# All reciprocal square roots of a fused attention and feed-forward layer move to GpSimd

### What does this kernel compute?

```python
def _rms_norm(t, w):                       # q and k, per head of 8 features
    var = jnp.mean(t * t, axis=-1, keepdims=True)
    return t * jax.lax.rsqrt(var + EPS) * w
...
y = xf + ffn_out
mu = y.mean(axis=-1, keepdims=True)
var = ((y - mu) ** 2).mean(axis=-1, keepdims=True)
y = (y - mu) / jnp.sqrt(var + EPS_LN) * norm_gamma + norm_beta
...
x = x + attention(layernorm(x), ...)
x = x + feed_forward(layernorm(x), ...)
```

### What does the change do?

The logarithm, the exponential and the Newton step go. GpSimd adds the epsilon with one operation and raises to the power -0.5 with a second, with a semaphore between them. For the heads the factor 1/8 of the mean is left out of the power and folded into the rotation weights. ScalarE no longer needs logarithms: it uses a table set that holds both exponential and tangent, and some table loads go. The hardware loop over batches 2 to 4 is written out on all engines.

```diff
         def over_batches(eng, body):
-            for b in range(2):
-                body(b)
-            with eng.Fori(2, B - 3) as b:
-                body(b)
-            for b in range(B - 3, B):
+            for b in range(B):
                 body(b)
...
# ScalarE
-                nc.scalar.preload_act_table_set("natural_log_exp_and_others")
-            def tanh_tables():
                 nc.scalar.preload_act_table_set("exp_and_others")
-            def rsqrt_start(out, tmp, in_, scale, eps, log_sem, done_sem, i):
-                nc.scalar.activation(tmp, in_, ACT.Ln, bias=eps, scale=scale).then_inc(log_sem, 1)
-                act.wait_ge(log_sem, i + 1)
-                nc.scalar.activation(out, tmp, ACT.Exp, scale=-0.5).then_inc(done_sem, 1)
...
                     if (k, s) == (B - 2, 18):
                         tanh(0)
-                        exp_tables()
...
# VectorE
-            def refine(v_in, scale, eps, r, buf, nw, i):
-                ncv.tensor_scalar(buf[:, 2, :], v_in, scale, eps, ALU.mult, ALU.add)
-                ncv.tensor_tensor(buf[:, 3, :], r, r, ALU.mult).then_inc(nw, 1)
-                dve.wait_ge(nw, 3 * i + 1)
-                ncv.scalar_tensor_tensor(buf[:, 2, :], buf[:, 2, :], -0.5, buf[:, 3, :], ALU.mult, ALU.mult)\
-                   .then_inc(nw, 1)
-                dve.wait_ge(nw, 3 * i + 2)
-                return ncv.scalar_tensor_tensor(buf[:, 4, :], buf[:, 2, :], 1.5, r, ALU.add, ALU.mult)\
-                    .then_inc(nw, 1)
...
             def head_norm(i):
-                dve.wait_ge(rq0, i + 1)
...
-                refine(rr[:, 0, :], 1.0 / HD, EPS_RMS, rr[:, 1, :], rr, nwq, i)
-                dve.wait_ge(nwq, 3 * i + 3)
+                dve.wait_ge(rq0, 2 * i + 2)
...
# GpSimd
+            def rsqrt(out, in_, eps, sem, i):
+                ncg.tensor_scalar(out, in_, 1.0, eps, ALU.mult, ALU.add).then_inc(sem, 1)
+                pool.wait_ge(sem, 2 * i + 1)
+                ncg.tensor_tensor(out, out, half[:, :].broadcast_to(list(out.shape)), ALU.pow).then_inc(sem, 1)
+            def heads_rsqrt(i):
+                pool.wait_ge(ss_done, 2 * i + 2)
+                if later(i, 1):
+                    pool.wait_ge(zn_done, i)
+                rsqrt(rr[:, 1, :], rr[:, 0, :], HD * EPS_RMS, rq0, i)
...
                 if k >= 1:
+                    norm2_rsqrt(b - 1)
+                if k < B - 3:
+                    norm1_rsqrt(b + 3)
+                if k >= 1:
                     store_xf(b - 1)
                 if k == B - 1:
                     spline_out(1, 0)
+                    norm3_rsqrt(0)
+                if k < B - 2:
+                    heads_rsqrt(b + 2)
                 if k < B - 1:
                     values(b + 1, 1)
```

More of the change, by code:

```diff
@@ L145, in build @@
         mv = sb("mv", [P, TT, 2])
-        lnr = sb("lnr", [P, 6, TT])
+        lnr = sb("lnr", [P, TT])
         xn = sb("xn", [P, TT, D])
@@ L150, in build @@
         sq = sb("sq", [P, TT, 2 * D])
-        rr = sb("rr", [P, 6, TT * 2 * H])
+        half = sb("half", [P, 1])
+        rr = sb("rr", [P, 2, TT * 2 * H])
         zn = sb("zn", [P, TT, 2 * D])
@@ L167, in build @@
         mvb = sb("mvb", [P, TT, 2])
-        lnrb = sb("lnrb", [P, 6, TT])
+        lnrb = sb("lnrb", [P, TT])
         xf1 = sb("xf1", [P, TT, D])
@@ L200, in build @@
         mvc = sb("mvc", [P, NT, 2])
-        lnrc = sb("lnrc", [P, 6, NT])
+        lnrc = sb("lnrc", [P, NT])
         psS = psum("psS", [P, 2, SW])
@@ L211, in build @@
         (const_in, w_in, x0_in, x1_in, xr_in, out_done, scr_done,
-         wsc_ready, rope_ready, zeros_ready,
-         stat1, mv1, ln1, r01, nw1, xn_ready, t1_done, xnT_done, z_done, z_copied, sq_done,
-         ss_done, lnq, rq0, nwq, rq_done, zn_done, rope_a, rope_b, qkr_done,
+         wsc_ready, rope_ready, zeros_ready, half_ready,
+         stat1, mv1, r01, xn_ready, t1_done, xnT_done, z_done, z_copied, sq_done,
+         ss_done, rq0, zn_done, rope_a, rope_b, qkr_done,
          kt_done, p1_done, rest_done, p2_done, parts_done,
@@ L217, in build @@
          op_done, onT_done, pr_done, x1_done,
-         stat2, mv2, ln2, r02, nw2, xf1_ready, xf_stored, xt_done, xfT_done, sc_done, sc_copied,
+         stat2, mv2, r02, xf1_ready, xf_stored, xt_done, xfT_done, sc_done, sc_copied,
          beyond_ready, smax_ready, smax_read, nmax_step, nmax_ready, shift_ps, shift_ready, shift_in,
@@ L221, in build @@
          ex_done, gate_step, u7_ready, line_step, line_ready, sel_ready, hot_ready, hot_done, hotT_ready, got_done, got_copied, hid_ready, gelu_done, prod_ready, comp_ready, tanh_done,
-         stat3, mv3, ln3, r03, nw3, yn_ready, centred, beta_in, out_ready, last_ready) = [sem(n) for n in (
+         stat3, mv3, r03, yn_ready, centred, beta_in, out_ready, last_ready) = [sem(n) for n in (
             "const_in w_in x0_in x1_in xr_in out_done scr_done "
-            "wsc_ready rope_ready zeros_ready "
-            "stat1 mv1 ln1 r01 nw1 xn_ready t1_done xnT_done z_done z_copied sq_done "
-            "ss_done lnq rq0 nwq rq_done zn_done rope_a rope_b qkr_done "
+            "wsc_ready rope_ready zeros_ready half_ready "
+            "stat1 mv1 r01 xn_ready t1_done xnT_done z_done z_copied sq_done "
+            "ss_done rq0 zn_done rope_a rope_b qkr_done "
             "kt_done p1_done rest_done p2_done parts_done "
@@ L229, in build @@
             "op_done onT_done pr_done x1_done "
-            "stat2 mv2 ln2 r02 nw2 xf1_ready xf_stored xt_done xfT_done sc_done sc_copied "
+            "stat2 mv2 r02 xf1_ready xf_stored xt_done xfT_done sc_done sc_copied "
             "beyond_ready smax_ready smax_read nmax_step nmax_ready shift_ps shift_ready shift_in "
@@ L234, in build @@
             "got_done got_copied hid_ready gelu_done prod_ready comp_ready tanh_done "
-            "stat3 mv3 ln3 r03 nw3 yn_ready centred beta_in out_ready last_ready").split()]
+            "stat3 mv3 r03 yn_ready centred beta_in out_ready last_ready").split()]
         stack_in = [sem(f"stack_in{j}") for j in range(NQ)]
@@ L251, in build @@
         ident = const[:, C_ID:C_ID + P]
-        eps_ln = const[:, C_EPS:C_EPS + 1]
-        eps_rms = const[:, C_EPS + 1:C_EPS + 2]
         block = ctx.enter_context(nc.Block())
         def over_batches(eng, body):
-            for b in range(2):
-                body(b)
-            with eng.Fori(2, B - 3) as b:
-                body(b)
-            for b in range(B - 3, B):
+            for b in range(B):
                 body(b)
@@ L704, in tanh @@
                 nc.scalar.activation(comp[:, :, c], comp[:, :, c], ACT.Tanh).then_inc(tanh_done, 1)
[L706 to L709, removed]
             def load_shift(b, j):
@@ L731, in body @@
                             copy_projected(b + 2, (s - 3) // 2)
[L732 to L735, removed]
                     if k >= 2:
@@ L743, in body @@
                             copy_heads(b - 1)
-                        if s == 7:
-                            norm2(b - 1)
                         if s == 11:
@@ L757, in body @@
                         tanh(0)
-                        exp_tables()
-                    if (k, s) == (B - 1, 9):
-                        last_norm(0)
                     if (k, s) == (B - 1, 14):
                         gelu(1)
-                        tanh_tables()
+                        exp_tables()
             def last_ones():
@@ L770, in last_ones @@
                 gate_exp(i - 1, 1)
-                exp_tables()
-                norm2(i)
-                last_norm(1)
                 copy_router(i)
@@ L779, in last_ones @@
                 gelu(2)
-                tanh_tables()
+                exp_tables()
                 gate_exp(i, 1)
                 tanh(2)
-                exp_tables()
-                last_norm(2)
                 copy_hot(i)
@@ L787, in last_ones @@
                 copy_got(i, 1, psC)
[L788 to L792, removed]
             for t in range(TT):
                 copy_projected(0, t)
-            norm_heads(0)
             for t in range(TT):
                 copy_projected(1, t)
-            norm_heads(1)
-            norm1(2)
             def main(exact):
@@ L871, in prepare_rotation @@
                 dve.wait_ge(w_in, 7 * 16)
-                ncv.tensor_scalar(wsq[:, 0], vec[:, V_QW:V_QW + HD], SCALE, None, ALU.mult)
-                prep(ncv.tensor_copy(wsq[:, 1], vec[:, V_KW:V_KW + HD]))
+                ncv.tensor_scalar(wsq[:, 0], vec[:, V_QW:V_QW + HD], SCALE * HD ** 0.5, None, ALU.mult)
+                prep(ncv.tensor_scalar(wsq[:, 1], vec[:, V_KW:V_KW + HD], HD ** 0.5, None, ALU.mult))
                 cos = const[:, C_COS:C_COS + TT * HD].rearrange("p (t d) -> p t d", t=TT)
@@ L919, in norm1 @@
             def norm1(i):
-                dve.wait_ge(r01, i + 1)
-                refine(mv[:, :, 1], 1.0, EPS_LN, lnr[:, 1, :], lnr, nw1, i)
-                dve.wait_ge(nw1, 3 * i + 3)
+                dve.wait_ge(r01, 2 * i + 2)
```

(71 more changed lines are left out.)

### What did one profiled run look like?

The page is one execution under the profiler, slowest core; times in us unless marked ns, Lnnn a source line. Parts: engine busy times, 40 slices in busy tenths (PEclk is TensorE's granted clock), DMA queues, the critical chain, the costliest instruction groups (busy, mean ns, idle before and its releaser), DMA issues.

```text
span 415.6 us, 7543 instructions
## 1 busy us (share of the span) xinstructions
PE 279.1 (67%) x2416; PEld 129.6 (31%) x2416; DVE 333.3 (80%) x957; ACT 225.7 (54%) x353; POOL 162.2 (39%) x166
## 2 busy tenths in 40 slices
PE   0631289789769987998798799957978684060010
PEld 0230123244334443444344344523433243040010
DVE  4778753865989789898988977889469878989987
ACT  1302078848755875686487568765796582014000
POOL 8123410330345143316505341657125342734640
PEclk9958559989997998999999889989898995555555
DMA  7205451224205211511431061142110000000311
GB/s 203 74 1 192 120 187 43 74 93 138 60 18 182 85 41 35 193 38 38 151 96 55 3 225 40 39 151 77 40 39 2 0 2 1 0 0 2 101 51 50
DMA packets 33826, 30.57 MB, mean 74 GB/s; under 512 B 3456, under 2 KB 31744, under 8 KB 33792
## 3 DMA queue, kind: packets, MB, share of 16 engines
q1 hardware_dynamic: 33792, 30.15, 23.4%
HBM read 15.46 MB, written 14.68 MB: 73 GB/s over the span
## 4 chain that ended last, share of the span: by engine, by line
DVE 44%; PE 29%; issue 13%; ACT 6%; POOL 5%; DMA 1%; DVEq 0%; SPq 0%; ACTq 0%; POOLq 0%
PE psO L468 8%; PE psS L437 5%; PE psA L388 4%; PE psC L370 4%; ACT pt L664 3%; PE psA L370 3%; DVE qkr L974 2%; DVE cell L1089 2%; POOL sq L1376 2%; DVE cell L1092 2%; DVE step L1086 2%; DVE sq L942 2%; PE psC L488 2%; DVE zn L960 2%; DVE oT L1023 2%
## 5 line engine op out<-in xcount | busy, mean ns | idle before, releaser
L664 ACT ACTIVATE pt<-psS 128x1024 f32<-128x1024 f32 x160 | 160.9, 1023 | 67.0 <-PE psS L451 66.0
L468 PE MATMUL psO<-pt,vaug 128*32 128x512 f32 (+3 forms) x1024 | 101.7, 472 | 0.0
L437 PE MATMUL psS<-stq,stk 51*128 51x256 bf16 (+3 forms) x512 | 69.7, 320 | 10.2 <-ACT pt L664 7.1
L451 PE MATMUL psS<-sooner_b,later_b 64*128 64x256 bf16 (+1 forms) x320 | 45.8, 264 | 0.0
L437 PEld LDWEIGHTS psS<-stq,stk 51*128 51x128 bf16 x512 | 21.0, 96 | 64.9 <-issue 39.7
L1376 POOL TENSOR_TENSOR sq<-zn,swt 128x512 f32<-128x512 f32 x16 | 24.9, 1574 | 41.5 <-DVE zn L960 41.5
L1384 POOL TENSOR_TENSOR parts<-rest,parts 128x512 bf16<-128x512 f32 x16 | 18.5, 1158 | 49.7 <-DVE parts L987 49.7
L370 PE MATMUL psC<-const,oT 128*128 128x128 f32 x128 | 21.8, 297 | 14.8 <-DVE sc L1065 5.8
L370 PE MATMUL psA<-const,qkr 128*128 128x128 f32 x52 | 10.5, 336 | 30.6 <-DVE qkr L974 16.8
L1429 POOL TENSOR_TENSOR xf<-xf,const 128x512 f32<-128x512 f32 (+1 forms) x8 | 8.4, 1055 | 57.5 <-DVE xf L1056 57.5
L468 PEld LDWEIGHTS psO<-pt,vaug 128*32 128x32 f32 x1024 | 20.7, 110 | 27.4 <-issue 27.3
(11 more groups left out here) (172 smaller groups left out, 581.3 us busy)
## 6 DMA issues: line engine op xcount, KB each, us to landing
stacks<-parts SPq DMA_DIRECT2D x16, 384.0 KB, 2.6
stq<-stacks SPq DMA_DIRECT2D x64, 96.0 KB, 2.2
stk<-stacks SPq DMA_DIRECT2D x64, 96.0 KB, 2.3
stacks<-parts SPq DMA_DIRECT2D x16, 256.0 KB, 2.8
xs<-x SPq DMA_DIRECT2D x8, 256.0 KB, 4.4
stacks<-parts SPq DMA_DIRECT2D x16, 128.0 KB, 2.6
out<-xs SPq DMA_DIRECT2D x8, 256.0 KB, 2.4
wqkv<-w_qkv_t SPq DMA_DIRECT2D x1, 192.0 KB, 4.2
```

What stands on the lines that cost most here:

```text
L437: nc.tensor.matmul(bank[:, at:at + T - kb * P], stk[64 * hh:64 * hh + SROWS, j, gg, kb * P:(kb + 1) * P], stq[64 * hh:64 * hh + SROWS, j, ...
L451: ins = nc.tensor.matmul(out, later_b[rows, :], sooner_b[rows, :].unsqueeze(1).broadcast_to([64] + shape), start=False, stop=True)
L468: ins = nc.tensor.matmul(psO[32 * c:32 * c + VW, j % 2, kb * P:T], vaug[:, kb, 4 * j + c, :], pt[:, j % 2, u * SW + off:u * SW + off + T - ...
L664: nc.scalar.activation(pt[:, j % 2, s * SW:(s + 1) * SW], psS[:, (j * SLOTS + s) % 2, :], ACT.Exp).then_inc(exp_done, 1)
```

### How fast was the old version?

| | |
|---|---|
| time, median of 3 runs | 415.98 us (415.01 to 417.72) |
| the profiled execution's own time | 417.87 us |
| its span in the profile | 415.6 us |
| TensorE busy | 279.1 us (67%) |
| VectorE busy | 333.3 us (80%) |
| ScalarE busy | 225.7 us (54%) |
| GpSimd busy | 162.2 us (39%) |
| chain that ended last, by engine | VectorE 44%, TensorE 29%, issue 13%, ScalarE 6%, GpSimd 5% |

### Did it help?

Slower: a run takes 34.9% more time than it did.

The kernel became slower: 561.64 us (median of 4 runs, 558.54 to 562.37) against 416.08 us, a ratio of 1.3485 with a 95% interval of 1.3443 to 1.3527. That is 145.6 us more.

What follows compares the result with a forecast made beforehand. The prediction took the chain through VectorE (head sums, Newton steps, normalised heads) to bound the kernel. 416 us less 17 saved plus 6 taken back by waiting on GpSimd gave near 406 us, with a range of 396 to 426 us.

Steps and rivals of the forecast that it cites:

- What bounds the kernel: In steady batches the chain ending last runs through VectorE: head sums, two Newton steps, normalised heads, with ScalarE's logarithms and exponentials.
- A power of "some 2 to 3 us": Heads' 128x128 root on GpSimd: some 2 to 3 us, making VectorE wait about 1 us a batch.
- the term of 6 us: VectorE's waits for the heads' power, with queueing behind other GpSimd work, take back some 6 us.
- Queueing behind other GpSimd work: Heads' root delayed in GpSimd's queue; counted within the some 6 us taken back, with no size of its own.
- About 17 us saved: 12 us over six steady batches, 2.6 us of table loads, perhaps 2 us for second norm, start and end.
- The two table loads at the end of batch 6: Where batch 6 ends, two table loads of 1.28 us in the chain are no longer needed: 2.6 us saved.
- Writing out the loop priced at nothing: The written-out loop over batches was given no effect on the time.
- VectorE would be ready for the normalised heads: Head sums begin at 145.57; without Newton steps VectorE would be ready near 148, where normalised heads had started at 149.56.
- The strongest way to the other side: Heads' power of some 7 us, VectorE standing 35 us or so over eight batches: about 432 us; slower by over 1%, chance 0.25.

### Why was the prediction wrong?

The main cause of the 146 us is the duration of one operation. The power of the heads' 128x128 takes GpSimd 20.8 us, eight times, and VectorE, which runs its program in order, stands idle for 160.6 us behind it. With only that power exchanged for a multiply, so that the heads were not normalised by their sums, the kernel took 402.3 us for 561.6.

- *What bounds the kernel: VectorE's chain through head sums, Newton steps and normalised heads.* This held. Nearly every us that VectorE waits there is a us of the kernel: with the multiply, 159.4 us of wait and 159.35 us of time went; with the power on a quarter of the columns, 39.5 us more of wait than with the multiply cost 38.7 us.
- *A power of "some 2 to 3 us" that takes back some 6 us.* This step failed. The only row used was a plain multiply of the same shape at 0.39 us, and the power was guessed at some five to eight times that. It measured 20.8 us, about 50 times that multiply, and 40 times the one of 0.52 us in its own place. So VectorE waited 20 us a batch where about 1 us was forecast, and the term of 6 us came out at 160.6. No row of the kernel before held a power, so nothing in the trace bounded its size from above, yet the range ended 10 us above the time before. Queueing behind other GpSimd work, the other part of the 6 us, was small: with the multiply VectorE waited 1.2 us in all.
- *About 17 us saved.* The mechanism held and the sum was too high: with the power replaced by a multiply, the kernel took 402.3 us against 415.8, so 13.5 us, queueing on GpSimd included. Differences of the medians, each uncertain by two or three us, part it roughly: 2.1 us from writing out the loop (413.67 with only that changed, against 415.8), 3.6 us from the layer norms' roots and the table loads together (410.06 with the heads' root back on ScalarE and VectorE, against 413.67), and 7.8 us from the heads' logarithm, exponential and Newton step (402.29 against 410.06). Without the loop, which the 17 us did not hold, that is 11.4 us. The two table loads at the end of batch 6 were not tried by themselves.
- *Writing out the loop priced at nothing.* By itself it made the kernel before about 2 us faster, ratio 0.9946 (0.9909 to 0.9983).
- *VectorE would be ready for the normalised heads about 2.4 us after the head sums begin (145.57 to near 148).* This held: in a steady batch of the kernel after it is ready 2.4 us after (278.19 to 280.58). Of these, the 1.7 us from the end of the sums (278.88) on can hide a root.
- *The strongest way to the other side: a power of some 7 us, VectorE standing 5 us a batch, 432 us in all.* This was the way it went, undersized. Its sum is also too low by its own terms: 5 us eight times is 40 us, not 35, and 416 less 17 plus 40 is 439 us. A power of 5.5 us, on 32 columns, already took the kernel to 441.0 us, and the true one is almost three times as long as the 7 us supposed. A chance of 0.25 for slower was too small for an operation without a price.

### What carries over to other kernels?

Before an operation is moved to an engine, find the time of that very function on that engine at that width. The cost of another function of the same shape was no guide here: a power cost 40 to 50 times a multiply. Short powers may still pay: the layer norms' powers on 4 and 8 columns took 1.0 to 1.7 us, and with them on GpSimd and four table loads fewer the kernel took 410.1 us, against 413.7 for the kernel before with its loop written out. The share of the powers in these 3.6 us was not parted from that of the table loads. When an engine that runs in order waits for a result, only the work that its program has put ahead of the wait can hide it, here 1.7 us, whatever the other engines have left to do.

### What did the runs show of the hardware?

- GpSimd's power goes by the column with a small constant. Medians or means were 1.02 to 1.09 us for 4 columns, 1.68 for 8, 5.5 for 32 and 20.8 for 128. From 32 to 128 that is (20.8 - 5.5) / 96, or 0.16 us a column, over a constant near 0.4 us. A multiply by one column, broadcast as the power's exponent is, took 0.40 us for 128 columns and 1.04 to 1.10 for 512, which is 1.7 to 1.8 ns a column, so a power's column costs some 90 times that of such a multiply. (Other multiplies cost more: the rotation's took 1.51 us for 512 columns.)
- The Trainium skill (GPSIMD Engine Reference, section 3.1, Elementwise) gives GpSimd's two-operand add as 4497 ns for 2048 columns, an estimate of 2.2 ns a column by that page. The trace agrees: the kernel's last adds of two whole operands took GpSimd 2.36 us for 1024 columns, 2.3 ns a column. The power is traced under the same name, TENSOR_TENSOR, at 160 ns a column: the name of the instruction alone does not give its cost.
- TensorE's granted clock fell in the stalls. It averaged 0.66 of 2.4 GHz in the 20.8 us of a power in which TensorE was busy for 4.96, and 0.85 in the 33 us after. In the last 13 us of that power (233 to 246 us), in which TensorE did nothing, it was 0.50, the lower level of 1.2 GHz. In two steady batches of the kernel before it was 0.95 and 1.00. TensorE's busy time rose by 10.5 us over the kernel with the multiply (289.8 against 279.3), but the lost time is already met by VectorE's wait, so the lower clock cost nothing that can be seen beside it.
